# Node work of the second attention pass cut into steps, with more unread matmul columns behind every chunk

**Profile.** How to read it: one execution, slowest core, us unless ns; L and a number is a source line. 1 busy time by engine, 2 the same in 40 slices (tenths; PEclk the granted TensorE clock), 3 DMA queues, 4 the chain that set the end, 5 groups by cost and what they waited for, 6 DMA issues and landing times.

```text
span 2721.7 us, 50969 instructions
## 1 busy us (share of the span) xinstructions
PE 2364.8 (87%) x12354; PEld 2019.2 (74%) x12453; DVE 1496.8 (55%) x6234; ACT 1205.4 (44%) x5193; POOL 1193.0 (44%) x1243
## 2 busy tenths in 40 slices
PE   3877778695479999999799898989869999999998
PEld 2555556554369999999578787878769988888887
DVE  5556566587456666664456666665643333443343
ACT  3667666673223333333233443433444444444443
POOL 3777777600177777772476666665312000000000
PEclk9856665697655555555896777776779999999999
DMA  3232332421244444441443333333433000000001
GB/s 90 62 123 63 124 123 64 134 74 57 81 109 112 110 108 110 109 122 41 123 111 89 93 91 86 95 88 83 136 161 121 17 27 24 25 24 24 24 25 59
DMA packets 174353, 227.40 MB, mean 84 GB/s; under 512 B 63552, under 2 KB 134409, under 8 KB 173929
## 3 DMA queue, kind: packets, MB, share of 16 engines
q0 software_dynamic: 50176, 131.74, 17.5%
q1 hardware_dynamic: 117070, 88.93, 10.7%
q10 hardware_dynamic: 6810, 3.40, 0.4%
HBM read 183.63 MB, written 40.29 MB: 82 GB/s over the span
## 4 chain that ended last, share of the span: by engine, by line
PE 71%; DVE 8%; issue 8%; POOL 4%; ACT 4%; DMA 3%; ACTq 1%; DVEq 0%; SPq 0%; POOLq 0%
PE banks L2729 9%; PE banks L2725 9%; PE banks L1757 7%; PE banks L1758 6%; PE banks L1760 5%; PE banks L1699 5%; POOL arena L229 4%; PE banks L2399 3%; PE banks L1763 3%; PE banks L2731 3%; PE banks L733 3%; PE banks L945 2%; PE banks L1761 2%; PE banks L736 2%; PE banks L1715 1%
## 5 line engine op out<-in xcount | busy, mean ns | idle before, releaser
L229 POOL DMA_INDIRECT arena<-gat_table,arena x392 | 400.2, 1021 | 303.9 <-PE banks L1763 147.8
L229 POOL DMA_INDIRECT arena<-value_table,arena x392 | 388.8, 992 | 319.8 <-DMA ed_table<-arena 200.7
L2725 PE MATMUL banks<-counts,u_parts 128*128 128x448 f32 x1323 | 491.4, 371 | 12.6 <-DVE u_parts L2855 12.6
L2729 PE MATMUL banks<-counts_even,u_parts 128*128 128x448 f32 x1323 | 486.1, 367 | 0.0
L229 POOL DMA_INDIRECT arena<-h_table,arena x392 | 375.0, 957 | 119.5 <-issue 92.3
L2903 DVE CAST counts_even<-counts 128x448 fp32r<-128x448 bf16 x450 | 163.8, 392 | 304.6 <-PE banks L2729 276.1
L733 PE MATMUL banks<-arena 128*128 128x425 bf16 x392 | 199.1, 508 | 94.9 <-ACT arena L789 80.6
L2725 PEld LDWEIGHTS banks<-counts,u_parts 128*128 128x128 f32 x1323 | 249.4, 188 | 33.4 <-issue 12.8
L736 PEld LDWEIGHTS banks<-arena 128*128 128x128 f32 x784 | 212.7, 295 | 75.3 <-issue 67.0
L2729 PEld LDWEIGHTS banks<-counts_even,u_parts 128*128 128x128 f32 x1323 | 249.6, 189 | 20.9 <-ACT counts_even L2831 0.2
L1760 PE MATMUL banks<-arena 128*128 128x136 f32 x784 | 210.6, 358 | 45.3 <-DVE arena L1630 39.3
(11 more groups left out here) (296 smaller groups left out, 4823.0 us busy)
## 6 DMA issues: line engine op xcount, KB each, us to landing
adj_rows<-arena SPq DMA_DIRECT2D x5, 4000.0 KB
arena<-ed_table SPq DMA_DIRECT2D x784, 0.5 KB
arena<-turned_rows SPq DMA_DIRECT2D x27, 448.0 KB, 3.3
counts<-adj_rows SPq DMA_DIRECT2D x1, 7200.0 KB, 20.4
arena<-h_table,arena POOLq DMA_INDIRECT x392
arena<-value_table,arena POOLq DMA_INDIRECT x392
arena<-gat_table,arena POOLq DMA_INDIRECT x392
counts<-adj_rows SPq DMA_DIRECT2D x1, 5600.0 KB, 17.7
```

The lines of the kernel that those rows point to most:

```text
L229: return e.indirect_dma_start(into, None, table, bass.IndirectOffsetOnAxis(ap=index.bitcast(U32), axis=0))
L2725: e.matmul(banks[:, 2 * r, 0:HALFW], weight, C_odd[:, w0:w0 + HALFW], start=start, stop=stop)
L2729: x = e.matmul(banks[:, 2 * r + 1, 0:HALFW], weight, tile(n), start=start, stop=stop)
```

**Old kernel.**

| what | value |
|---|---|
| time, median of 3 runs | 2716.14 us (2715.48 to 2717.23) |
| profiled execution | 2723.47 us, span 2721.7 us |
| TensorE busy | 2364.8 us (87%) |
| VectorE busy | 1496.8 us (55%) |
| ScalarE busy | 1205.4 us (44%) |
| GpSimd busy | 1193.0 us (44%) |
| chain that ended last | PE 71%, DVE 8%, issue 8%, POOL 4%, ACT 4%, DMA 3% |

**Reference program.**

```python
def _gat_layer(x, src, dst, W, a_src, a_dst, concat):   # second layer: concat is False
    for h in range(8):
        Wh = x @ W[h]
        e = leaky_relu((Wh @ a_src[h])[src] + (Wh @ a_dst[h])[dst], 0.2)
        att = _seg_softmax(e, dst, n)
        out = segment_sum(att[:, None] * Wh[src], dst, num_segments=n)
        outs.append(out)
    return jnp.mean(jnp.stack(outs, axis=0), axis=0)

x2 = relu(segment_sum((w / max(deg[dst], 1e-16))[:, None] * (x2 @ W)[src], dst))
x = x + jnp.maximum(x1, x2)
h = jnp.maximum(_layernorm(x, axis=-1), 0.0)
# then 9 times: h = segment_sum(norm[:, None] * h[row], col)
```

**Change tried.**

- Behind every chunk of the second pass stand matmuls of 512, 512 and 256 unread columns, where there were 512 and 256 in the first rounds and 512 from the eighth round on.
- The node work of a block is cut into steps laid in different slots of two batches. ScalarE applies the weights' scale while it evicts; VectorE no longer multiplies, and its five steps (4 heads added, 2 heads, 1 head and maximum, residual and statistics, aggregate) lie in slots 7, 9, 3, 4 and 7.
- The load of the heads' weights starts behind three batches and not ahead of the first; VectorE waits for it in the sixth round.
- The last two blocks keep their products and their eviction between pass and diffusion; their VectorE steps, root and normalization lie in the first slots of the diffusion, which starts with other blocks.

```diff
-                if i:
-                    nodes.begin_sp(e)
                 for b in range(NBATCH):
+                    if i and b == RE:
+                        nodes.begin_sp(e)
...
                         if c is not None:
                             sums(c)
-                            busy(512, *(() if i and p >= min(nodes.begins) else (256,)))
+                            busy(512, 512, 256)
...
+            def scaled(self, e, b, part):
                 weight_sums, three = self.places(b, part)
                 e.wait_ge(self.product.sem, self.product.at(3 * b + part + 1))
...
+                e.wait_ge(self.weighed.sem, self.weighed.at(b + 1))
+                for q in range(3):
+                    h = 3 * part + q
+                    x = e.activation(self.scaled_in(h, 1, b)[:, 0, :], three[:, q, :], ACT.Copy if h < H else ACT.Relu, scale=self.SV[b % 2][:, h:h + 1])
+                x.then_inc(self.copied.sem, 1)
...
+            def summed(self, e, b, step):
...
-                do(e.tensor_tensor(heads(0, H), heads(0, H), SV[:, 0:H].unsqueeze(2).broadcast_to([P, H, D]), ALU.mult))
-                do(e.tensor_scalar(self.own(H, b), self.own(H, b), SV[:, H:H + 1], 0.0, ALU.mult, ALU.max))
...
+                if step < 2:
+                    n = (4, 2)[step]
                     do(e.tensor_tensor(heads(0, n), heads(0, n), heads(n, n), ALU.add))
...
+            def dve_at(self, e, p, q):
+                first, second, third = self.begins.get(p), self.ends.get(p), self.ends.get(p - 1)
+                if q == 3 and first is not None:
+                    self.weigh(e, first)
+                if q in (7, 9) and second is not None:
+                    self.summed(e, second, (q - 7) // 2)
+                if q in (3, 4, 7) and third is not None:
+                    self.summed(e, third, {3: 2, 4: 3, 7: 4}[q])
...
-                e.wait_ge(ends.added.sem, ends.added.at(NB))
+                e.wait_ge(ends.product.sem, ends.product.at(3 * NB))
+                e.wait_ge(ends.added.sem, ends.added.at(LATE[0]))
                 returned(2, 0, 9, 1)
...
             def dve(e):
+                for k in range(2, 5):
+                    ends.summed(e, LATE[0] - 1, k)
                 for b in LATE:
                     ends.weigh(e, b)
-                for b in LATE:
-                    ends.summed(e, b)
-                ends.variances(e, G_LATE)
-                ends.scales(e, G_LATE)
...
                 for n in range(-8, COUNT):
+                    ends.late_dve(e, n)
```

More of the change, by code:

```diff
@@ L1654, in dve @@
                 for p in range(NBATCH + 4):
-                    if i and p == 1:
+                    if i and p == 4:
                         nodes.degrees(e)
+                    if i and p == 5:
+                        nodes.halves(e)
                     for q in range(SLOTS):
@@ L1674, in dve @@
                             logits(p)
[L1675 to L1682, removed]
+                        if i:
+                            nodes.dve_at(e, p, q)
                         if q == 8 and p < NBATCH:
@@ L1772, in pe @@
                             sums(c)
-                            busy(512, *(() if i and p >= min(nodes.begins) else (256,)))
[L1774 to L1780, removed]
+                            busy(512, 512, 256)
+                        if i:
+                            nodes.pe_at(e, p, q)
                         if q == 1 and p < NBATCH:
@@ L1788, in pe @@
                             turn_back(p - 2)
[L1789 to L1792, removed]
                         if q == 8 and p < NBATCH:
@@ L1873, in act @@
                             turned(p)
[L1874 to L1881, removed]
+                        if i:
+                            nodes.act_at(e, p, q)
                         if q == 6 and 2 <= p < NBATCH + 2:
@@ L1888, in act @@
                             high_part(p - 2)
+                whole = PER * (NGR - 1)
+                for c in range(NC - 7, whole):
+                    store(c)
                 keep_shared(NGR - 1)
-                for c in range(NC - 7, NC):
+                for c in range(whole, NC):
                     store(c)
@@ L2324, in build @@
         PIECES = [tuple(range(0, 14, 2)), tuple(range(18, 24)), tuple(range(1, 18, 2)), (24,), (14, 16)]
-        SOURCES = PIECES[0] + PIECES[1][:3] + PIECES[2] + PIECES[1][3:] + PIECES[3] + PIECES[4]
+        SOURCES = PIECES[0] + PIECES[1][:2] + PIECES[2] + PIECES[1][2:] + PIECES[3] + PIECES[4]
         RETURNED = {sb: j for j, piece in enumerate(PIECES) for sb in piece}
@@ L2353, in __init__ @@
                 self.groups_end = {p: b // 4 for p, b in self.ends.items() if b % 4 == 3 and b < 20}
+                self.raw, self.weighed = node_tail.use(NB), tables_stored.use(NB)
+                late = [(b, k) for b in (NB - 2, NB - 1) for k in range(5)]
+                self.late_steps = {n - 2: step for n, step in enumerate(late)}
+                self.late_end = len(late) - 2
             def wait(self, e, sb):
@@ L2363, in home, with sums, scaled_in @@
                 return self.spare if b == 12 else self.own(H, b - 13)
+            def sums(self, h, n, b):
+                return ACC[:, h:h + n, b * P:(b + 1) * P]
             def own(self, h, b):
                 return ACC[:, h, b * P:(b + 1) * P]
+            def scaled_in(self, h, n, b):
+                if b < self.EARLY:
+                    return self.sums(h, n, b)
+                low = 2 * D + (b - self.EARLY) * D
+                return at(U_at, [H + 1, 4 * D])[:, h:h + n, low:low + D]
             def places(self, b, part):
@@ L2403, in evicted, with keep_weights @@
                 e.wait_ge(self.copied.sem, self.copied.at(3 * b + parts))
-            def copies(self, e, b, part):
+            def keep_weights(self, e, b):
+                weight_sums, three = self.places(b, 0)
+                e.wait_ge(self.product.sem, self.product.at(3 * b + 1))
+                e.activation(self.SV[b % 2], weight_sums, ACT.Copy).then_inc(self.raw.sem, 1)
+            def scaled(self, e, b, part):
                 weight_sums, three = self.places(b, part)
                 e.wait_ge(self.product.sem, self.product.at(3 * b + part + 1))
[L2408 to L2412, removed]
+                e.wait_ge(self.weighed.sem, self.weighed.at(b + 1))
[3 more added lines that the diff above has]
+                x.then_inc(self.copied.sem, 1)
             def weigh(self, e, b):
-                do, settle = dve_own.do, lambda: dve_own.settle(e)
                 SV = self.SV[b % 2]
[L2417 to L2422, removed]
+                e.wait_ge(self.raw.sem, self.raw.at(b + 1))
+                dve_own.do(e.tensor_scalar_max(SV, SV, 1e-16))
+                dve_own.settle(e)
+                e.reciprocal(SV, SV).then_inc(self.weighed.sem, 1)
+            def summed(self, e, b, step):
                 do, settle = dve_own.do, lambda: dve_own.settle(e)
@@ L2425, in summed @@
                 x = self.XB[:, b - self.SPANS[g][0], :]
-                SV = self.SV[b % 2]
-                heads = lambda h, n: ACC[:, h:h + n, b * P:(b + 1) * P]
-                self.evicted(e, b, 3)
+                heads = lambda h, n: self.scaled_in(h, n, b)
+                one = lambda h: heads(h, 1)[:, 0, :]
+                if step == 0:
+                    self.evicted(e, b, 3)
                 settle()
-                do(e.tensor_tensor(heads(0, H), heads(0, H), SV[:, 0:H].unsqueeze(2).broadcast_to([P, H, D]), ALU.mult))
@@ L2431, in summed @@
-                do(e.tensor_scalar(self.own(H, b), self.own(H, b), SV[:, H:H + 1], 0.0, ALU.mult, ALU.max))
-                settle()
-                for n in (4, 2, 1):
+                if step < 2:
+                    n = (4, 2)[step]
                     do(e.tensor_tensor(heads(0, n), heads(0, n), heads(n, n), ALU.add))
+                if step == 2:
+                    do(e.tensor_tensor(one(0), one(0), one(1), ALU.add))
                     settle()
-                do(e.tensor_tensor(self.own(0, b), self.own(0, b), self.own(H, b), ALU.max))
@@ L2437, in summed @@
[L2437 to L2443, removed]
+                    do(e.tensor_tensor(one(0), one(0), one(H), ALU.max))
+                if step == 3:
+                    e.wait_ge(self.x_in.sem, self.x_in.at(16 * (g + 1)))
+                    e.tensor_tensor(x, x, one(0), ALU.add).then_inc(self.added.sem, 1)
+                    e.wait_ge(self.added.sem, self.added.at(b + 1))
+                    do(e.bn_stats(self.stats[b % 2], x))
@@ new lines, in summed, with late_dve, late_act @@
+                if step == 4:
+                    do(e.bn_aggr(self.mv[:, b, :], self.stats[b % 2]))
+            def late_dve(self, e, n):
+                if n in self.late_steps:
+                    self.summed(e, *self.late_steps[n])
+                if n == self.late_end:
+                    self.variances(e, self.NS - 1)
+                if n == self.late_end + 2:
```

(69 more changed lines are left out.)

**Forecast.** The prediction took TensorE and its clock to bound the second edge pass; -70 (periods) + 7 (early columns) - 14 (last blocks) - 3 (later load) = -80 us gave 2636 us, range 2590 to 2690 us.

**Outcome.** Change in run time: -2.2%.

The kernel after takes 2656.15 us (median of 8 runs, 2653.05 to 2661.05) where the kernel before takes 2716.69 us: a ratio of 0.978, 95% interval 0.9769 to 0.979. The profiled execution after has a span of 2659.2 us, 62.5 us less than the one before.

What follows compares the result with a forecast made beforehand.

Steps and rivals of the forecast that it cites:

- TensorE's clock bounds the pass: Second edge pass: TensorE, and its clock, are the bound; busy 72.67 of 80 us at a granted clock of 0.70.
- Cutting the node work into steps of at most about 0.7 us should remove the lump: Second edge pass, each period: shorter VectorE steps remove a 2.3 us lump and with it the fall of the clock.
- The lump: Second edge pass: TensorE's idle time when VectorE's unbroken node work holds back the next chunk's weights, 2.3 us.
- The period: Second edge pass, two batches: 21.24 - 2.3 + 5.1 = 24.0 us, or about 23.5; about 70 us less over 21 periods.
- The price of the columns: Second edge pass: 768 more unread columns behind 16 chunks cost 5.1 us a period.
- Short waits still drop the clock: Rival, second edge pass: added columns at the lower clock cost about 10 us a period, about 2860 us; slower had chance 0.13.
- predicted 7: Rounds ahead of the node work: 512 columns more on about 35 chunks cost some 7 us.
- the later load of the heads' weights: Start of the second edge pass: the later weight load frees VectorE's start, a few us, 3 in the sum.
- not by 14: Between the last blocks' first product and the diffusion, 19.4 us: VectorE's share leaves the path, about 14 us.

**Why the prediction was right, and where a step failed.**

The prediction said 2636 us (2590 to 2690), faster with a chance of 0.84; the kernel after takes 2656.15 us, so direction and range hold. The median fell by 60 us where the sum had 80. A period below is the time from one block's first product to the next block's, two batches; "the old columns" are those of the kernel before, 512 behind each chunk from the eighth round on, and "1280 columns" those of the change.

**Main cause.** VectorE's unbroken node work held up the weights of the next chunk, TensorE idled and its granted clock fell from 1.00 to 0.50 for part of the period. The change takes two multiplications (1.22 and 0.28 us) out of that work. With the rest left in one run, which then lasts 2.69 us and not 4.18, with the old columns and the other parts of the change in place, the kernel took 2605.75 us, 0.9597 of the time before. With two VectorE operations of the same size put back into that run it took 2758.65 us, ratio 1.0154: some 1.4 us a block on VectorE, 35 us over 25 blocks, are worth about 150 us, because they decide the clock (0.60 against 0.89 in the stretch from 1640 to 1720 us). VectorE was busy only 48.66 of 80 us there, but whether the same work would cost as much in short steps was not tried. Of this gain the 1280 columns take about 50 us back, which leaves the 60 us.

**That TensorE's clock bounds the pass: right for the kernel before.** The clock went from 0.70 to 1.00 in the steady stretch, and the period fell with it. The Trainium skill (TensorE: Matmul & The Clock Gate, section "What's actually happening") says that the throttled state is the default and that activity releases it; the traces agree, with 0.70 in the kernel before, where TensorE waited 28.1 us of 400 for VectorE, and 1.00 in the kernel after, where it did not.

**"Cutting the node work into steps of at most about 0.7 us should remove the lump": this step failed as a cause.** The lump was the right culprit, but the gain does not need the cutting. With the old columns the kernel takes 2607.18 us with the steps spread and 2605.75 us with them in one run. It is enough that ScalarE takes over the multiplications, to which the prediction gave no term. In the second of these kernels GpSimd issues its gathers with at most 0.3 us between them, so a further gain from spreading could not have shown there. Whether spreading gains beside 1280 columns was not tried.

**The period: 23.5 to 24.0 us predicted, 23.50 measured.** Against 26.61 us over the same 22 periods this is -68.5 us, predicted about -70; that figure goes with 23.5 us, and 24.0 us would have given about -58. The price of the columns was right too: an undisturbed period takes 18.31 us with 512 columns and 23.53 us with 1280, 5.2 us more, predicted 5.1. What the prediction missed is that taking the columns away does not give these 5.2 us back in full: with 512 and 768 columns behind each chunk the mean period is 22.06 and 21.27 us. With 768 GpSimd's gathers set the pace, 60 in 80 us; with 512 TensorE and VectorE wait for gathered rows at times, and the clock also falls in some periods. The change with 768 columns takes 2605.36 us. The last 512 columns behind each chunk thus cost about 50 us.

**"Short waits still drop the clock" beside added columns, 2860 us: wrong.** The kernel before with only the new columns holds 1.00 and takes 2682.07 us, ratio 0.9866. Columns hold the clock even with the long run in place, but fill the time that they win back.

**The small terms.** From the first gather to the first block's first product the kernel takes 5.2 us more (predicted 7, less 3 for the later load of the heads' weights); the kernel with the last blocks' steps put back, with the same code there, takes 7.2 us more, so some 2 us of this are variation. With the old columns in the first rounds, and the later load, the stretch takes 83.8 to 84.3 us against 84.6 before: the later load is worth less than 1 us and not 3, and this term was mis-sized. From the last two blocks' first product to the diffusion the time fell from 19.4 to 9.7 us, by 9.7 us and not by 14 (the 11.6 us of the table begin a block earlier); with the last blocks' VectorE steps put back ahead of the diffusion, about 6 us of it are lost again. Two losses were not in the sum. The diffusion takes 5.8 us longer from its first product to the end; TensorE waits there, ahead of row products, for ScalarE to empty the bank that they go to, in this line of its waits after, from 1958 to 2060 us:

```profile
PE banks L2802 <- ACT arena L2862: 4.1, 6, 0.8
```

In the kernel before, the same products waited for nothing. The other 6.4 us lie ahead of the second pass, within what executions vary by: over six profiles with the same code up to there, that stretch ends between 1322.6 and 1334.9 us.

**What to carry to other kernels.**

When an engine feeds TensorE at short intervals, look at the longest run of side work that it does without a break, and first move work out of that run to an engine with idle time; here 1.4 us a block decided between a clock of 0.60 and one of 0.89. Unread columns can also hold the clock, but add them last, one size at a time, and stop when the next engine sets the pace: they help while they fill waits, and what they take beyond that is time lost (about 50 us here). Try the parts of a change alone: here everything but the new columns gave 0.9583 of the time before, the new columns alone 0.9866, and both together 0.978.

**What the runs showed that was not expected.**

- The clock held at 1.00 beside an unbroken VectorE run of 4 us once 1280 columns stood behind every chunk; TensorE's longest wait for the weights was then 0.7 us, where it was 2.2 us before.
- VectorE's multiplication over 1,024 columns took 1224 ns in the mean in the kernel before (15 of them, 1560 to 1960 us). The Trainium skill (VectorE: DVE Perf Modes, section "The TRN2 errata") gives (N + 151) / 0.96 ns for an fp32 addition of two tensors; taken for a multiplication too, that is an estimate of 1224 ns for N = 1024, and the trace agrees.
- With fewer columns the pass meets the gather: 1.33 us each on GpSimd's queue, most of them 0.95 us of work and 0.30 us of issue in the timeline of the kernel with 768 columns. With 512 columns and VectorE's five steps in one run the mean period is 21.21 us, the same pace. A further gain in this pass would have to start there; none was tried.
